# Query heads of a windowed attention: float16 parts of a scaled fold in place of float32r parts

## The chip, the core and the metric

The kernel runs on one core of a Trainium2 chip. The metric is the device time of one execution in microseconds. One execution was also taken by the hardware profiler; its rows are read below.

## The reference

The input x is 32 sequences of 256 tokens with 128 channels, 8192 tokens in all. Three residual steps follow one another. The first and the third add half of a feed-forward block (FFN) to x, and the second adds an attention block:

```
x = x + 0.5 * ffn(layernorm(x))
x = x + attention(layernorm(x))
x = x + 0.5 * ffn(layernorm(x))

ffn(y):        y_prev = y shifted by one token
               xr = mu_r*y + (1-mu_r)*y_prev ;  xk = mu_k*y + (1-mu_k)*y_prev
               sigmoid(xr @ W_r.T) * (relu(xk @ W_k.T)**2 @ W_v.T)
attention(z):  zn = rms_norm(z) * gamma ;  q, k, v = zn @ W_qkv    (16 heads of 64)
               scores = q k' / 8 in blocks of 32 queries against their own and the block before
               softmax, times v, times sigmoid(zn @ W_gates + b_gates), @ W_out
```

Since q and k enter only through q k', the kernel never makes them. With the 128 channels of z as rows, the score of a query and a key is z_key' gamma (W_k W_q') gamma z_query. The kernel multiplies W_k and W_q for every head once ("the fold", 128x128 a head), makes `t = fold' z_query` for each head, and then takes `z_key' t`. The values and the output weights are folded in the same way (`fold_vo`).

## The kernel before, in words

The tokens go through in 16 groups of 512 (four tiles of 128, one "quad" each). The work is a pipeline over slots: in slot s the attention of group s runs in four quads q = 0 to 3, while the first FFN runs for groups s+2 and s+3 and the second for groups s-2 and s-1. Every engine has its own instruction queue, written out by hand in this order; semaphores join them. There is no planner.

One quad on TensorE: scores of the next quad (`scores`, L552, 16 products with 32 columns of keys as weights); the softmax factor of this quad (L372); the output of the quad before (`output`, L379); the shift of the next quad's scores by their maxima (L576); four query heads for the next group (`folded_queries`, `query_head`, L322 to L327); FFN units; P times z (`products`, L396 with the high part of P and L401 with the low part); more FFN units, among them `ffn_k_split` (L290 to L293). In q = 3 the heads are those of group s+2, in q = 0 to 2 those of group s+1.

A query head is three float32r products of 128x512 that are summed in one PSUM bank: fold low part times z high part (L324), fold high times z low (L325), fold high times z high (L326). `zT_hi` and `zT_lo` are the two parts of the turned z of a group (`z_split`, L891, on VectorE at the end of q = 2). ScalarE copies each finished head to `t` (`query_out`, L633); the bank is needed again by `products`.

ScalarE in a quad: normalisations (q = 2, 3), `high` (L669), the two exponentials of the scores (L779), a key copy (`key_high`, L610, in q = 0 and q = 3), four query copies, other copies, the masks for the next scores (L761), four copies of U (L674). VectorE: maxima (L1124) to the shift rows (L1133), the products of P with the factor (`by_factor`, L910), the token mix (L876, L878), `low` (L914), `output_sum` (L918), the sums (L1143) to the factor rows (L1155). GpSimd (POOL) has few operations: token differences (L1208), squares (L1218), the low part of the FFN key input (`key_low`, L1213) and residual sums (L1224); each is put behind a semaphore of VectorE that says where in the quad it may begin. GpSimd's `key_low` of the first FFN waits for `output_sum` of q = 3 and is read by L293.

The prologue (L458) loads the weights, scales them by gamma on ScalarE (`scaled_weights`, L638), transposes them on TensorE (`transposed_weights`, L334), copies them out (`weights_out`, L642), folds them (`folded_qk`, L341), copies the fold's high part out on ScalarE (`folded_out`, L648) and takes the low part on VectorE (`fold_low`, L1008). `stay_awake` issues products with zeros (L269). Beside this, group 0 and group 1 go through the first FFN, and z of group 0 is made on VectorE (L990), turned on TensorE (`turn`, L275) and copied to `zT` on ScalarE (`turned_z`, L620).

Of the kernel before, what the change touches and what calls it, by code (L numbers as in the profile page):

```python
# [6 lines left out]
SEQ, WINDOW = 256, 32  # L7
GROUP = 512
# [41 lines left out]
def macaron(nc, x_in, gamma, w_qkv, w_gates, b_gates, w_out, w_r, w_k, w_v, mu_r, mu_k, consts, out):  # L50
# [8 lines left out]
    with ctx:  # L59
# [18 lines left out]
        fold_qk = [sb(n, [128, HEADS, 128], f32r) for n in ("fold_qk_hi", "fold_qk_lo")]  # L78
# [10 lines left out]
        zT_hi = sb("zT_hi", [128, GROUP], f32r)  # L89
        zT_lo = sb("zT_lo", [128, GROUP], f32r)  # L90
# [75 lines left out]
        s_khi, s_klo = ([sem(f"{n}{i + 1}") for i in range(2)] for n in ("s_khi", "s_klo"))  # L166
        s_link, s_store = sem("s_link"), sem("s_store")
# [88 lines left out]
        def _(pe):  # L256
# [72 lines left out]
            def transposed_weights(part):  # L329
                pe.wait_ge(s_scaled, part + 1)  # L330
# [127 lines left out]
            def prologue():  # L458
# [10 lines left out]
                stay_awake(0, 7)  # L469
                transposed_weights(0)  # L470
                ffn_k(7, 0, 0)
                ffn_r(6, 0, 0)
                transposed_weights(1)
                ffn_v(7, 0, 0)
                pe.wait_ge(s_trc, 5)
                folded_qk(0)
                folded_qk(1)
                turn(6, y[0], s_yTp[0], 2, s_y[0], s_yT[0])
# [28 lines left out]
            def slot(g, s, quads):  # L507
# [25 lines left out]
                def scores(q):  # L533
# [12 lines left out]
                    if q == 3:  # L546
                        pe.wait_ge(s_tev, HEADS * (g + 2))
                    for i in range(2):
# [41 lines left out]
        def _(act):  # L590
# [54 lines left out]
            def folded_out(hb):  # L645
                act.wait_ge(s_fold, hb + 1)
                for odd in range(2):
                    act.activation(fold_heads(fold_qk[0], odd, hb), fold_bank(2 * odd + hb), ACT.Copy  # L648
                                   ).then_inc(s_foldhi, 1)
# [61 lines left out]
            def prologue():  # L711
# [6 lines left out]
                scaled_weights(0)  # L718
                scaled_weights(1)
                weights_out(0)  # L720
                weights_out(1)
                relu(7, 0, 0)
                tanh(6, 0, 0)
                weights_out(2)
                weights_out(3)
# [91 lines left out]
        def _(dve):  # L817
# [19 lines left out]
            dve.memset(wg[:, HEADS:], 0.0)  # L837
            dve.memset(zeros[:, :], 0.0)
# [52 lines left out]
            def z_split(gg):  # L891
                dve.wait_ge(s_zT, gg + 1)
                together(link(dve.tensor_copy(zT_hi[:, :], zT[gg % 2][:, WINDOW:])))
                dve.tensor_tensor(zT_lo[:, :], zT[gg % 2][:, WINDOW:], zT_hi[:, :].bitcast(f32), ALU.subtract  # L894
# [91 lines left out]
            def prologue():  # L986
# [17 lines left out]
                def fold_low(n):  # L1004
# [3 lines left out]
                    dve.tensor_tensor(fold_heads(fold_qk[1], odd, hb), fold_bank(2 * odd + hb),  # L1008
                                      fold_heads(fold_qk[0], odd, hb).bitcast(f32), ALU.subtract).then_inc(s_foldlo, 1)
# [194 lines left out]
        def _(pool):  # L1204
# [22 lines left out]
            def slot(g, s, quads):  # L1227
# [21 lines left out]
                if group(s + 3):  # L1249
                    if group(s + 2):  # L1250
                        pool.wait_ge(s_zsplit, g + 3)
# [36 lines left out]
```

## Time and profile before

| what | value |
|---|---|
| median of 3 runs | 846.89 us (845.51 to 847.21) |
| profiled execution, its own time | 844.47 us |
| its span, first to last instruction | 842.7 us |
| mean granted TensorE clock | 0.995 |

The span is what the views of the profile divide. The profiled execution's own time holds 1.8 us around it. Busy times are sums of durations on one engine. Products overlap in TensorE's pipeline, so the distance between the starts of two of them is less than the duration of one. The chain of waits is followed back from the last instruction, and its pieces, in order of time, don't overlap.

### The profile page before, as it was taken

Reading aid. Unit: us, or ns where it says so; the run is one execution under the profiler, and the core shown is the slowest. Engines: PE = TensorE matmul, PEld = TensorE weight load, DVE = VectorE, ACT = ScalarE, POOL = GpSimd, SP = SyncE. Lnnn points to the kernel's source line nnn. Section 1 sums busy time; section 2 is a strip of 40 time slices with the busy share of each in tenths; the row PEclk is TensorE's granted clock in tenths of the full one; section 3 lists DMA queues with packets and bytes.
Section 4 is the critical chain, followed back from the end, with each engine's and each line's share of the span. In section 5 each row is a group of like instructions: output and inputs, shape, how many; then the busy total and the mean of one; then the engine's idle time right before and its main releaser. Section 6 shows DMA issues by size and latency. Waiting matters only on the chain.

```text
span 842.7 us, 17608 instructions
## 1 busy us (share of the span) xinstructions
PE 817.9 (97%) x6623; PEld 583.5 (69%) x6624; DVE 729.8 (87%) x2177; ACT 636.5 (76%) x1262; POOL 132.7 (16%) x118
## 2 busy tenths in 40 slices
PE   8989999999999999999999999999999999999886
PEld 5756667776776776776677677677667767766565
DVE  6888898888889988888998888899888888878987
ACT  5657779687777968778796977878697786867553
POOL 0010101212121121212112121121212112010101
PEclk9999999999999999999999999999999999999999
DMA  9200000000000000000000000000000000000001
GB/s 270 81 26 1 25 2 2 24 14 26 14 25 2 14 25 14 26 13 26 1 14 26 14 25 14 26 1 14 26 14 25 14 26 2 14 26 13 1 1 39
DMA packets 19300, 20.30 MB, mean 24 GB/s; under 512 B 2064, under 2 KB 13328, under 8 KB 19216
## 3 DMA queue, kind: packets, MB, share of 16 engines
q1 hardware_dynamic: 18640, 19.17, 7.3%
q8 instruction: 53, 0.87, 0.4%
q14 instruction: 31, 0.25, 0.1%
q10 hardware_dynamic: 576, 0.01, 0.0%
HBM read 6.85 MB, written 4.19 MB: 13 GB/s over the span
## 4 chain that ended last, share of the span: by engine, by line
PE 68%; DVE 18%; ACT 11%; issue 2%; DMA 0%; DVEq 0%; ACTq 0%
PE ps L379 19%; PE ps L552 10%; PE ps L300 6%; PE ps L396 5%; PE ps L324 5%; PE ps L326 5%; PE ps L325 5%; ACT t L633 4%; DVE m_half L1124 3%; ACT P_hi L669 3%; PE ps L576 2%; PE ps L401 2%; PE ps L372 2%; ACT P L779 2%; DVE shift_rows L1133 2%
## 5 line engine op out<-in xcount | busy, mean ns | idle before, releaser
L379 PEld LDWEIGHTS ps<-fold_vo,U 128*128 128x128 f32 x2048 | 237.8, 193 | 6.8 <-issue 3.5
L379 PE MATMUL ps<-fold_vo,U 128*128 128x128 f32 x2048 | 242.2, 277 | 0.1
L669 ACT ACTIVATE P_hi<-P 128x512 f16<-128x512 f32 x128 | 78.6, 631 | 119.6 <-DVE P L910 118.1
L633 ACT ACTIVATE t<-ps 128x512 f32<-128x512 f32 x256 | 140.1, 606 | 7.7 <-PE ps L326 2.7
L674 ACT ACTIVATE U<-ps 128x512 f32<-128x512 f32 x256 | 132.3, 616 | 15.8 <-PE ps L401 15.8
L1124 DVE TRANSPOSE_TENSOR_REDUCE m_half<-ps 128x16 f32<-128x512 f32 x128 | 89.3, 709 | 42.4 <-PE ps L552 34.8
L552 PE MATMUL ps<-t,zT 128*32 128x512 f32 x1024 | 123.1, 598 | 1.3 <-ACT ps L761 0.6
L324 PE MATMUL ps<-zT_hi,fold_qk_lo 128*128 128x512 f32 x256 | 101.2, 395 | 0.8 <-DVE zT_lo L894 0.8
L326 PE MATMUL ps<-zT_hi,fold_qk_hi 128*128 128x512 f32 x256 | 101.1, 395 | 0.0
L325 PE MATMUL ps<-zT_lo,fold_qk_hi 128*128 128x512 f32 x256 | 101.0, 394 | 0.0
L914 DVE TENSOR_TENSOR P_lo<-P,P_hi 128x1024 f16<-128x1024 f32 x64 | 78.0, 1219 | 23.7 <-ACT P_hi L669 23.7
L1143 DVE TRANSPOSE_TENSOR_REDUCE d_half<-P 128x16 f32<-128x512 f32 x128 | 82.8, 684 | 0.0
L910 DVE TENSOR_TENSOR P<-P,ps 128x512 f32<-128x512 f32 x128 | 81.7, 680 | 0.8 <-PE ps L372 0.8
L779 ACT ACTIVATE P<-ps 128x512 f32<-128x512 f32 x128 | 69.2, 593 | 14.8 <-PE ps L576 14.8
L761 ACT ACTIVATE ps<-cst 128x512 f32<-128x512 f32 x126 | 71.1, 612 | 0.0
L1208 POOL TENSOR_TENSOR xk<-yT 128x512 f32<-128x512 f32 x29 | 30.2, 1040 | 244.1 <-DVE zT_lo L894 145.7
L552 PEld LDWEIGHTS ps<-t,zT 128*32 128x32 f32 x1024 | 26.8, 109 | 58.5 <-issue 50.3
L1224 POOL TENSOR_TENSOR x<-x,tanh_r 128x512 f32<-128x512 f32 x28 | 36.6, 1306 | 189.2 <-DVE nbias L870 144.9
L1213 POOL TENSOR_TENSOR xk_lo<-xk,xk_hi 128x512 fp32r<-128x512 f32 x27 | 34.5, 1279 | 153.3 <-DVE x L918 153.3
L324 PEld LDWEIGHTS ps<-zT_hi,fold_qk_lo 128*128 128x128 f32 x256 | 48.5, 190 | 13.4 <-issue 1.0
L325 PEld LDWEIGHTS ps<-zT_lo,fold_qk_hi 128*128 128x128 f32 x256 | 48.4, 189 | 11.0
L326 PEld LDWEIGHTS ps<-zT_hi,fold_qk_hi 128*128 128x128 f32 x256 | 48.3, 189 | 10.7
(136 smaller groups left out, 1256.9 us busy)
## 6 DMA issues: line engine op xcount, KB each, us to landing
z_own<-z_parts SPq DMA_DIRECT2D x16, 256.0 KB, 2.3
out_dram<-x SPq DMA_DIRECT2D x15, 256.0 KB, 2.3
z_prev<-z_parts SPq DMA_DIRECT2D x16, 192.0 KB, 2.6
t<-in_L_attn_W_qkv_dram SPq DMA_DIRECT2D x3, 512.0 KB, 5.5
z_prev<-z_parts SPq DMA_DIRECT2D x16, 48.0 KB, 2.2
x<-in_L_attn_x_dram SPq DMA_DIRECT2D x2, 256.0 KB, 3.3
t<-in_L_attn_W_out_dram SPq DMA_DIRECT2D x1, 512.0 KB, 8.0
cst<-in_constants_dram SPq DMA_DIRECT2D x1, 280.0 KB, 5.8
```

The lines of the kernel that those rows point to most:

```text
L324: mm(ps[:, bank, :], fold_qk[1][:, h, :], zT_hi[:, :], start=True, stop=False)
L325: mm(ps[:, bank, :], fold_qk[0][:, h, :], zT_lo[:, :], start=False, stop=False)
L326: mm(ps[:, bank, :], fold_qk[0][:, h, :], zT_hi[:, :], start=False, stop=True).then_inc(s_t, 1)
L379: op = mm(ps[:, bank, 0:128], U[:, h, :, :].rearrange("p b q -> p (b q)"), fold_vo[:, h, :], start=(h == 0), stop=(h == HEADS - 1))
L552: op = mm(S[32 * j:32 * j + 32, i, :], zT[own][:, keys:keys + 32], t[own][:, :, 32 * b:32 * b + 32], start=False, stop=True, skip_group_ch ...
L633: act.activation(t[gg % 2][:, h, :], ps[:, bank, :], ACT.Copy).then_inc(s_tev, 1)
L669: act.activation(P_hi[:, i, :], P[quad % 2][:, i, :], ACT.Copy).then_inc(s_phi, 1)
L674: act.activation(U[:, :, b, :], prod(b).rearrange("p (h q) -> p h q", q=WINDOW), ACT.Copy).then_inc(s_uev, 1)
L779: act.activation(P[(q + 1) % 2][:, i, :], S[:, i, :], ACT.Exp).then_inc(s_exp, 1)
L910: dve.tensor_tensor(half, half, ps[:, bank, :], ALU.mult).then_inc(s_pn, 1)
L1124: op = dve.tensor_reduce(m_half[:, HEADS * i:HEADS * i + HEADS], S[:, i, :].rearrange("p (h n) -> p h n", n=32), AX.X, ALU.max, negate=Tru ...
L1143: op = dve.tensor_reduce(d_half[:, HEADS * i:HEADS * i + HEADS], P[(q + 1) % 2][:, i, :].rearrange("p (h n) -> p h n", n=32), AX.X, ALU.ad ...
```

## The change

`fold_qk` and `zT_hi`, `zT_lo` become float16. So that the fold's parts fit that type's range, the fold is scaled by one number that is worked out on the chip: ScalarE squares the folds and sums them (with gamma on the rows), TensorE adds over the partitions with a matrix of ones, and VectorE makes from it an approximate inverse root with the bit trick, times 2 to the 14th. `fold_rows` holds this number times gamma for each row, and takes gamma's place in the query and key weights, which are no longer scaled before they are transposed. `key_rows` holds the inverse number times gamma; GpSimd multiplies the turned z of each group (`zT`, the keys of the scores) by it in place, once the gates and the split have read it. TensorE waits for that before the scores of q = 3.

In the prologue TensorE's order changes: one run of seven zero products goes, both pairs of query and key weights are transposed at once, the first half of the fold comes ahead of the third FFN product, and the small product with ones follows the second half. ScalarE's squares stand ahead of the normalisation of group 1.

```diff
-        fold_qk = [sb(n, [128, HEADS, 128], f32r) for n in ("fold_qk_hi", "fold_qk_lo")]
+        fold_qk = [sb(n, [128, HEADS, 128], f16) for n in ("fold_qk_hi", "fold_qk_lo")]
+        squares = sb("squares", [128, 4])
+        ones = sb("ones", [128, 128])
+        square_sum, scale, unscale, fold_rows, key_rows = (
+            sb(n, [128, 1]) for n in ("square_sum", "scale", "unscale", "fold_rows", "key_rows"))
...
-        zT_hi = sb("zT_hi", [128, GROUP], f32r)
-        zT_lo = sb("zT_lo", [128, GROUP], f32r)
+        zT_hi = sb("zT_hi", [128, GROUP], f16)
+        zT_lo = sb("zT_lo", [128, GROUP], f16)
...
             def transposed_weights(part):
-                pe.wait_ge(s_scaled, part + 1)
+                if part < 2:
+                    pe.wait_ge(s_wqkv[part], 16)
+                else:
+                    pe.wait_ge(s_scaled, 1)
...
                 turn(6, y[0], s_yTp[0], 1, s_y[0], s_yT[0])
-                stay_awake(0, 7)
                 transposed_weights(0)
+                transposed_weights(1)
                 ffn_k(7, 0, 0)
                 ffn_r(6, 0, 0)
-                transposed_weights(1)
-                ffn_v(7, 0, 0)
                 pe.wait_ge(s_trc, 5)
                 folded_qk(0)
+                ffn_v(7, 0, 0)
                 folded_qk(1)
+                pe.wait_ge(s_squares, 4)
+                take(6)
+                mm(ps[:, 6, 0:4], ones[:, :], squares[:, :], start=True, stop=True).then_inc(s_squaresum, 1)
+                holder[6] = (s_scale, 1)
                 turn(6, y[0], s_yTp[0], 2, s_y[0], s_yT[0])
                 stay_awake(7, 5)
                 transposed_weights(2)
...
                     if q == 3:
                         pe.wait_ge(s_tev, HEADS * (g + 2))
+                        pe.wait_ge(s_keys, g + 2)
...
             def folded_out(hb):
                 act.wait_ge(s_fold, hb + 1)
+                act.wait_ge(s_scale, 1)
                 for odd in range(2):
-                    act.activation(fold_heads(fold_qk[0], odd, hb), fold_bank(2 * odd + hb), ACT.Copy
-                                   ).then_inc(s_foldhi, 1)
+                    act.activation(fold_heads(fold_qk[0], odd, hb), fold_bank(2 * odd + hb), ACT.Copy,
+                                   scale=fold_rows[:, 0:1]).then_inc(s_foldhi, 1)
+
+            def folded_squares(hb):
+                act.wait_ge(s_fold, hb + 1)
+                for odd in range(2):
+                    unread = (xr, xk, kact, tanh_r)[2 * hb + odd][1]
+                    act.activation(unread[:, :].rearrange("p (j c) -> p j c", c=128), fold_bank(2 * odd + hb), ACT.Square,
+                                   scale=gam[:, 0:1],
+                                   accum_out=squares[:, 2 * hb + odd:2 * hb + odd + 1]).then_inc(s_squares, 1)
...
                 act.wait_ge(s_gam, 16)
-                scaled_weights(0)
-                scaled_weights(1)
-                weights_out(0)
-                weights_out(1)
+                for b in range(4):
+                    weights_out(b)
                 relu(7, 0, 0)
                 tanh(6, 0, 0)
-                weights_out(2)
-                weights_out(3)
+                folded_squares(0)
+                folded_squares(1)
                 act.wait_ge(s_norm1, 1)
...
-                dve.tensor_tensor(zT_lo[:, :], zT[gg % 2][:, WINDOW:], zT_hi[:, :].bitcast(f32), ALU.subtract
+                dve.tensor_tensor(zT_lo[:, :], zT[gg % 2][:, WINDOW:], zT_hi[:, :], ALU.subtract
...
-                    dve.tensor_tensor(fold_heads(fold_qk[1], odd, hb), fold_bank(2 * odd + hb),
-                                      fold_heads(fold_qk[0], odd, hb).bitcast(f32), ALU.subtract).then_inc(s_foldlo, 1)
+                    dve.scalar_tensor_tensor(
+                        fold_heads(fold_qk[1], odd, hb), fold_bank(2 * odd + hb), fold_rows[:, 0:1],
+                        fold_heads(fold_qk[0], odd, hb), ALU.mult, ALU.subtract).then_inc(s_foldlo, 1)
...
                 together(link(aggregates(2)))
+                dve.wait_ge(s_gam, 16)
+                dve.wait_ge(s_squaresum, 1)
+                together(link(dve.tensor_reduce(square_sum[:, :], ps[:, 6, 0:4], AX.X, ALU.add)))
+                together(link(dve.tensor_scalar(scale[:, :].bitcast(i32), square_sum[:, :].bitcast(i32), -0.5,
+                                                float(0x5F3759DF + (14 << 23)), ALU.mult, ALU.add)))
+                dve.tensor_scalar(fold_rows[:, :], scale[:, :], gam[:, 0:1], None, ALU.mult).then_inc(s_scale, 1)
                 together(linked(scale_and_bias(8, 12)))
...
-                dve.wait_ge(s_gam, 16)
+                together(link(dve.reciprocal(unscale[:, :], scale[:, :])))
+                dve.tensor_scalar(key_rows[:, :], unscale[:, :], gam[:, 0:1], None, ALU.mult).then_inc(s_keyrows, 1)
...
+            def scaled_keys(gg):
+                pool.wait_ge(s_gp, gg + 1)
+                pool.wait_ge(s_zsplit, gg + 1)
+                keys = zT[gg % 2][:, WINDOW:]
+                pool.tensor_scalar(keys, keys, key_rows[:, 0:1], None, ALU.mult).then_inc(s_keys, 1)
...
                 if group(s + 3):
-                    if group(s + 2):
-                        pool.wait_ge(s_zsplit, g + 3)
+                    pool.wait_ge(s_zsplit, g + 3)
                     difference(0, g + 3)
+                if group(s + 2):
+                    pool.wait_ge(s_shiftrows, QUADS * g + 5)
+                    scaled_keys(g + 2)
+                if group(s + 3):
                     pool.wait_ge(s_outadd, QUADS * g + QUADS - 1)
                     key_low(0, g + 3)
...
             square(0, 1)
+            pool.wait_ge(s_keyrows, 1)
+            scaled_keys(0)
             pool.wait_ge(s_kp[0], 2)
             difference(0, 2)
+            scaled_keys(1)
             each_slot(slot)
```

## Rows read from the trace of the kernel before

**Rows 1.** The page: busy time of each engine, and the chain by engine.
```profile
PE 817.9 (97%) x6623; PEld 583.5 (69%) x6624; DVE 729.8 (87%) x2177; ACT 636.5 (76%) x1262; POOL 132.7 (16%) x118
...
PE 68%; DVE 18%; ACT 11%; issue 2%; DMA 0%; DVEq 0%; ACTq 0%
```

**Rows 2.** The chain of waits over the whole span, by line.
```profile
by line: PE ps L379 19.2%; PE ps L552 10.2%; PE ps L300 6.4%; PE ps L396 5.5%; PE ps L324 5.1%; PE ps L326 5.1%; PE ps L325 5.1%; ACT t L633 3.6%; DVE m_half L1124 2.9%; ACT P_hi L669 2.6%; PE ps L576 2.5%; PE ps L401 2.4%; PE ps L372 2.3%;
```

**Rows 3.** The chain in order of time, one period: start us, us, what.
```profile
431.42 1.92 PE ps L552 x16
...
438.02 0.23 PE ps L324
...
440.75 0.44 PE ps L275 x4
...
442.08 0.97 PE ps L396 x16
443.06 0.43 PE ps L401 x8
443.49 0.43 PE ps L290
...
450.23 0.46 PE ps L576 x2
450.70 0.23 PE ps L324
...
453.46 0.89 PE ps L300 x8
...
480.97 1.93 PE ps L552 x16
```

**Rows 4.** TensorE's timeline, prologue, products with zeros: start us, us, engine, line, operation.
```profile
6.60 2.11 PE L269 MATMUL ps<-zeros 128*128 128x512 bf16 x9
...
21.65 1.24 PE L269 MATMUL ps<-zeros 128*128 128x512 bf16 x5
```

**Rows 5.** The chain in a later q=0, through ScalarE.
```profile
746.15 0.24 PE ps L576
...
748.02 1.98 ACT t L633 x4
...
750.13 1.04 PE ps L396 x16
```

**Rows 6.** Timeline of VectorE and of POOL in the period of rows 3.
```profile
435.53 1.28 DVE L910 TENSOR_TENSOR P<-P,ps 128x512 f32<-128x512 f32 x2
...
448.41 1.28 DVE L910 TENSOR_TENSOR P<-P,ps 128x512 f32<-128x512 f32 x2
...
440.34 1.28 POOL L1213 TENSOR_TENSOR xk_lo<-xk,xk_hi 128x512 fp32r<-128x512 f32 x1 [6.92 <-DVE x L918]
...
448.56 1.04 POOL L1218 TENSOR_TENSOR kact<-kact 128x512 f32<-128x512 f32 x1 [3.88 <-DVE shift_rows L1133]
```

**Rows 7.** Timeline of the prologue, and two windows: stretch, engines' busy us, PEclk.
```profile
16.08 1.64 ACT L728 ACTIVATE y<-x,nbias,nscale 128x128 f32<-128x128 f32 x4
...
19.52 1.14 ACT L638 ACTIVATE t<-t,gam 128x1024 f32<-128x1024 f32 x1
20.56 1.07 ACT L648 ACTIVATE fold_qk_hi<-ps 128x512 fp32r<-128x512 f32 x2
...
16.29 2.06 PE L341 MATMUL ps<-t 64*128 64x128 f32 x32
...
23.38 0.66 PE L275 MATMUL ps<-cst,z 128*128 128x128 f32 x4 [0.49 <-DVE z L990]
...
19.22 0.38 DVE L849 BATCH_NORM_AGGREGATE mean_var<-stats 128x2 f32<-128x6 f32 x4
...
55.00:56.00 1.00, 0.00 (x0) 0.00 (x0) 0.93 (x4) 0.00 (x0) 0.00 (x0) 1.00 0.00 0
56.00:57.00 1.00, 0.96 (x2) 0.79 (x3) 1.00 (x2) 0.39 (x1) 0.94 (x1) 0.56 0.00 0
```

More of the change, by code:

```diff
@@ L166, in macaron @@
         s_khi, s_klo = ([sem(f"{n}{i + 1}") for i in range(2)] for n in ("s_khi", "s_klo"))
+        s_squares, s_squaresum, s_scale, s_keyrows, s_keys = (
+            sem(n) for n in ("s_squares", "s_squaresum", "s_scale", "s_keyrows", "s_keys"))
         s_link, s_store = sem("s_link"), sem("s_store")
@@ L837, in _ @@
             dve.memset(wg[:, HEADS:], 0.0)
+            dve.memset(ones[:, :], 1.0)
+            dve.memset(squares[:, :], 0.0)
             dve.memset(zeros[:, :], 0.0)
```

## The prediction

> **What bounds the kernel now.** I read the page's busy times and chain first, then the chain as a list in order of time, then the timeline of the prologue and of one period. TensorE is busy for 97% of the span and holds 68% of the chain [rows 1]; a busy TensorE can still be waiting, so the chain decides. By line, the three float32r products of a query head (L324, L325, L326) have 5.1% of the chain each [rows 2]: 15.3% of 842.7 us = 128.9 us is the most that faster query products can work on. The listed chain shows where they count: in the quads q=3, 0 and 1 TensorE follows TensorE from the scores on, while in q=2 the chain passes over VectorE to ScalarE, through four copies of query heads and two of the mask, and only then to the scores (L552) at 431.42 [rows 3]. One group is one such period, 431.42 to 480.97. What is saved on query products in q=2 is lost in that ScalarE chain; it isn't part of the 128.9 us.
>
> **The query products.** Twelve float32r products of 512 columns take 440.75 - 438.02 = 2.73 us in q=3 and 453.46 - 450.70 = 2.76 us in q=0 [rows 3], so 0.229 us a step. The change makes both operands float16. Nearest rows for a 16-bit step at the same granted clock: nine bfloat16 products of 128x512 with a weight load each take 2.11 us, five take 1.24 us [rows 4], so (2.11 - 1.24)/4 = 0.2175; and eight row-tiled float16 products, two rounds of four, take 0.43 us, 0.215 a round [rows 3]. I take 0.2165. The saving is 128.9 x (1 - 0.2165/0.229) = 7.0 us, or 0.15 us a quad over some 42 quads, and the heads of the prologue. Bounds: 0.215 gives 7.9 us; the far end is a step that doesn't shrink, 0 us.
>
> The Trainium skill ("TensorE: Matmul & The Clock Gate", Back-to-back issue gap) gives two figures for a 16-bit product of 512 columns: 215.7 ns when only products stand back to back, and some 131 ns sustained in a stream of weight load and product. The trace's stream of such pairs steps at 217.5 ns, beside the first. The second is a rival below.
>
> What is late next: in q=0 ScalarE has a key copy ahead of its four query copies. Where that chain ends last (a later quad), it is 750.13 - 746.39 = 3.74 us from the end of the first shift product to the first product with P [rows 5]. In q=0 of the period shown TensorE needs 454.35 - 450.46 = 3.89 us (450.23 plus half of 0.46; 453.46 plus 0.89) [rows 3]. So 0.15 us of cover is there, about the saving; and where ScalarE releases them, the sixteen products take 1.04 us and not the 0.97 of 442.08 [rows 3, 5]. That is 0.07 x 14 = 1 us if q=0 always tips. I take half: the gain is 6.5 us.
>
> **The multiplication on GpSimd.** Once a group POOL multiplies 128x512 float32 in place, behind VectorE's shift rows of q=3 and ahead of the key difference that waits for output_sum. The trace has no such one-input operation; nearest are two-input ones of the same size, 1.04 us (the square) and 1.28 us [rows 6]. I take 1.0 us, bounds 0.7 to 5 us. In the slot shown POOL is idle 6.92 us ahead of key_low at 440.34; the shift rows are written before VectorE's factor products begin at 435.53, which leaves 440.34 - 435.53 = 4.8 us of the wait as cover [rows 6]. So it costs 0 up to 4.8 us and its excess beyond. The new wait of TensorE for it stands ahead of the scores of q=3, a whole period after the multiplication: 0. POOL's difference ahead of it keeps its place.
>
> What VectorE does beside it is the second cover. In q=0 the square runs from 448.56 beside VectorE's products of P with a PSUM tile, and these take 1.28 us for two there as well as in q=3 without POOL [rows 6]: 0.
>
> The Trainium skill speaks against this placement ("GPSIMD Engine Reference", Specifications): the engine shares its SBUF interfaces with VectorE, in conflict where a VectorE instruction has two SBUF inputs. Next in VectorE's queue is the token mix, which has two. The rows above show only a PSUM input beside POOL; no row shows the other. By that rule the mix would start up to the multiplication's own length later, and the sum would stay: the mix's reader is the FFN product behind the turn of 440.75, some 4 us after those products of P end at 436.8 [rows 3, 6], and the mix itself is two instructions of 512 columns.
>
> Per group VectorE's split into zT_hi and zT_lo stays two instructions over the same 512 columns; nothing is added to its chain there: 0.
>
> **The prologue** pays. Two scalings of 1024 columns go from ScalarE (1.14 us each, as the third [rows 7]); ScalarE then waited for the key product, which waits for VectorE's mix, so this gives 0. Added on ScalarE: four squares of 128x512 from PSUM, by the fold copies 1.07/2 = 0.54 us each [rows 7], and 0 to 0.2 us each for the accumulator, which no row shows. Folding one half takes 2.06/2 = 1.03 us on TensorE; the weight transposes are now done before, so both halves together with the FFN product between them end earlier by the 0.9 us of those transposes, near 17.5 and not 18.35 [rows 7], the first half near 15.6. The last two squares end near 18.7 (19.1 with the accumulator). Only behind them come the four normalisations, 1.64 us, which ended at 17.72: now 20.35.
>
> Meanwhile the sum of squares needs a small product, about 0.3 us, near 19.1. VectorE is through with the aggregates at 19.60 [rows 7], so it hardly waits there; its three small operations cost about 0.2 us each, 0.6 us ahead of z. The new fold_rows are there near 20.2, so ScalarE's fold copies are not held by them. Behind the normalisations stand in ScalarE's queue: fold copies 1.07 to 21.45, the turned copy 0.55 to 22.0, the third scaling 1.14 to 23.15. That scaling ended at 20.66, so TensorE's third weight transposes begin 2.5 us later, at 23.2. After them in its queue: 0.93 us of transposes, five zero products (5 x 0.2175 = 1.1 [rows 4]), then the turn of z. That gives 25.2 against 23.38 [rows 7], where TensorE had waited 0.49 us for z. So the z path is 1.8 us later; z itself, 0.6 to 0.75 us later on VectorE, is covered.
>
> Then the clock. TensorE will stand nearly idle from 17.5 to 20.4. In the trace it does nothing from 55 to 56, and the granted clock goes from 1.00 (2.4 GHz) to 0.56 in the next microsecond [rows 7]. At 1.2 GHz the transposes and the zero products ahead of z, 2 us, would take up to 2 us more. I take 0.6 of that. Prologue: 1.8 + 0.6 = 2.4 us; bounds 1.5 us (no clock loss, squares a little shorter than the fold copies) to 4.5 us (accumulators and a full clock loss).
>
> **Sum**, against the profiled execution's 844.47 us (span 842.7, the rest lies around it): -6.5 + 2.4 = -4.1, so 840.4 us. The median of the runs is 846.89, 2.4 us above the profile; there the same -4.1 gives 842.8 us, and this is the prediction.
>
> **Rivals.**
> - Eaten by ScalarE and VectorE. ScalarE's query copies (4 in 1.98 us [rows 5]) and VectorE's chain catch up in q=0 and q=1, and only q=3 gains: 14 x 0.15 = 2.1 us, plus 0.7 in the prologue's heads, against 2.4: 846.5 us. For it: VectorE is busy for 87% [rows 1], and q=0 has only 0.15 us. Against it: q=1 has no key copy on ScalarE. 16%.
> - Slower: a change of type on TensorE costs. After the float16 products at 443.06 the first float32r product takes 0.43 and not 0.23 us [rows 3], 0.20 more. If it is the type, each quad's float16 heads pay that once at their end and perhaps at their start: 42 x (0.20 - 0.15) + 2.4 = +4.5 us, or 851.4 (with both ends 860). It decides from 0.09 us a quad. Against it: those products are row-tiled, so the step may belong to the tiling. 10%. The same sign, at +2.4 to +4.5 us, would have a float16 step that stays at 0.229: 4%.
> - The multiplication is far dearer than 4.8 us: at 7 us, 2.2 us less what TensorE has in hand, over 14 groups up to 20 us. Nothing in the trace speaks for it. 2%.
> - More gain: the step is 0.215, q=0 never tips, no clock is lost: -7.9 + 1.8 = -6.1, 840.8; or less than that by 2 us where periods close up. 13%.
> - The page's 131 ns: a head would leave TensorE in 0.39 us, ScalarE's copies (0.5 us each) would bound the quads, and by the chain of rows 5 about 0.15 in q=0 and 0.65 in q=1 and q=3 could go, 14 x 1.45 = 20 us: 829 us. The 2.11 us for nine speaks against it. 1%.
>
> **How the numbers follow.** The forecast as told holds 54%, its own range 840.3 to 845.6. 0.2% (1.7 us, about what the measurement can tell) sets the bounds at 845.2 and 848.6. Faster: 50 of the forecast's 54, the 14 of the last two, 3 of the eaten gain: 67%. Same: 4, 12 and 2 of the step that stays: 18%. Slower: 15%. The range that leaves out under 2 in 10: 839.0 to 848.4.
>
> **What would show it.** In the profile after: L324 to L326 step at 0.216 us, with their weight loads hidden as now; the chain's distance from the first query product to the product behind the twelfth is 2.60 us; one POOL multiplication of about 1 us a group, and key_low still released by output_sum; z's turn near 25 us, and a granted clock under 1.00 near 20 to 24 us. The first steady scores of a slot then stand 2.4 us later at the beginning and 4 us earlier by the end. I am wrong if the FFN product behind the query heads starts with 0.1 us or more of a gap, or if q=0 and q=1 wait for ScalarE's copies in every slot.

## The result, and the profile after

The changed kernel takes 843.48 us in the median of 20 runs (842.1 to 846.68), the kernel before beside it 846.64 us (844.76 to 847.52). The ratio of all these runs, which is not that of the two medians, is 0.9978, 95% interval 0.9968 to 0.9988: 1.9 us faster (1.0 to 2.7), where 4.1 were forecast. The medians alone stand 3.2 us apart, for the runs of the two kernels scatter over 4.6 and 2.8 us. The median lies within 0.7 us of the forecast and inside its range; that is in part the luck of this scatter, as the gain by the ratio is less than half of the one forecast. The profiled execution of the changed kernel took 844.48 us, span 842.7 us, the same as the one before (844.47). So the two profiles show a change that moved several microseconds in both directions and ended at zero. They are not typical of their kernels: the one before lies 2.2 us under its kernel's median, the one after 1.0 us above.

The page after, busy time of each engine and the chain by engine (compare [rows 1]):

```profile
PE 810.4 (96%) x6618; PEld 513.0 (61%) x6619; DVE 732.2 (87%) x2184; ACT 636.4 (76%) x1268; POOL 157.6 (19%) x134
...
PE 55%; DVE 30%; ACT 13%; issue 2%; DMA 0%; DVEq 0%; ACTq 0%
```

TensorE has 7.5 us less to do and its weight loads 70 us less; VectorE's share of the chain rises from 18% to 30%. Where the time went is read from one event that both kernels have in every quad, the start of the scores. Each row of this table is a start taken from TensorE's timeline (us):

| start of the scores | before | after | difference |
|---|---|---|---|
| first of all | 43.66 | 46.78 | +3.12 |
| a q=3 in the middle | 431.42 | 431.68 | +0.26 |
| the next q=0 | 444.31 | 444.43 | +0.12 |
| the next q=1 | 456.58 | 456.62 | +0.04 |
| the next q=2 | 469.07 | 468.94 | -0.13 |
| the next q=3 | 480.97 | 480.85 | -0.12 |
| last of all | 805.80 | 803.52 | -2.28 |
| last product's start | 838.72 | 838.72 | 0 |

In this pair of executions the prologue costs 3.12 us, the quads give 5.40, and the tail behind the last scores takes 2.28 back. A slot gains 0.14 in q=3, 0.08 in q=0, 0.17 in q=1 and nothing in q=2, 0.38 in all.

The chain after, in order of time, same period as in [rows 3]: start us, us, what.

```profile
431.68 1.92 PE ps L567 x16
...
438.27 0.23 PE ps L331
438.50 0.22 PE ps L332
438.72 0.22 PE ps L333
...
440.88 0.44 PE ps L282 x4
...
453.43 0.89 PE ps L307 x8
454.32 1.05 PE ps L407 x16
...
456.69 1.90 PE ps L567 x16
458.59 0.02 issue
458.61 0.73 DVE m_half L1157
```

Twelve float16 products take 440.88 - 438.27 = 2.61 us in q=3, 0.2175 a step. In q=0 the products with P now take 1.05 us and not 0.97, the mark of a release by ScalarE [rows 5]; the gain of q=0 is the same small one in all full slots (12.19 to 12.21 us from its scores to the next, 12.27 before). And in q=1 the chain passes from the scores straight to VectorE.

VectorE and POOL in that period, then POOL's operations over the whole span (instructions' busy us, mean ns, idle before them):

```profile
435.96 1.56 POOL L1249 TENSOR_SCALAR zT<-zT,key_rows 128x512 f32<-128x512 f32 x1 [2.29 <-DVE shift_rows L1166]
440.59 1.27 POOL L1253 TENSOR_TENSOR xk_lo<-xk,xk_hi 128x512 fp32r<-128x512 f32 x1 [3.07 <-DVE x L942]
...
436.97 0.75 DVE L900 SCALAR_TENSOR_TENSOR xr<-xk,mu,yT 128x512 f32<-128x512 f32 x1
437.63 0.74 DVE L902 SCALAR_TENSOR_TENSOR xk<-xk,mu,yT 128x512 f32<-128x512 f32 x1
```
```profile
L1249 POOL TENSOR_SCALAR zT<-zT,key_rows 128x512 f32<-128x512 f32 x16 | 25.0, 1565 | 44.0 <-DVE shift_rows L1166 42.1 <-issue 1.9
```

The multiplication takes 1.56 us, dearer than the two-input operations of [rows 6], and POOL still waits 3.07 us behind it for VectorE. The first mix instruction of VectorE runs beside its last 0.55 us and takes 0.75 us, against 0.74 for the second, which runs alone.

The prologue's timeline after, ScalarE and then TensorE (compare [rows 7]):

```profile
15.96 0.69 ACT L671 ACTIVATE xr<-ps,gam 128x512 f32<-128x512 f32 x1 [0.50 <-PE ps L352]
16.54 0.19 ACT L671 ACTIVATION_READ_ACCUMULATOR xr<-ps,gam 128x1 f32 x1
...
18.14 0.69 ACT L671 ACTIVATE kact<-ps,gam 128x512 f32<-128x512 f32 x1 [0.73 <-PE ps L352]
...
19.48 1.64 ACT L750 ACTIVATE y<-x,nbias,nscale 128x128 f32<-128x128 f32 x4
...
22.63 1.15 ACT L653 ACTIVATE t<-t,gam 128x1024 f32<-128x1024 f32 x1
...
14.75 1.16 PE L352 MATMUL ps<-t 64*128 64x128 f32 x16
15.84 1.16 PE L307 MATMUL ps<-ffn_wT,kact 128*128 128x128 f32 x8
16.93 1.16 PE L352 MATMUL ps<-t 64*128 64x128 f32 x16
...
22.20 1.91 PE L276 MATMUL ps<-zeros 128*128 128x512 bf16 x4 [0.22 <-issue]
23.91 1.54 PE L345 MATMUL ps<-cst,t 128*128 128x128 f32 x8
...
26.37 0.60 PE L282 MATMUL ps<-cst,z 128*128 128x128 f32 x4
```

The window of the prologue with the lowest clock: stretch, engines' busy us, granted clock, DMA share, GB/s.

```profile
22.00:24.00 2.00, 1.80 (x5) 0.63 (x5) 1.76 (x10) 2.00 (x4) 0.00 (x0) 0.50 1.05 292
```

A square costs ScalarE 0.69 us and a read of the accumulator of 0.19 behind it. The normalisation starts at 19.48 and not at 16.08; the granted clock is 0.50 (1.2 GHz) from 22 to 24, where the four zero products take 1.91 us; z is turned at 26.37 and not at 23.38.

The tail on TensorE, before and then after. Each has three gaps in which it waits for VectorE; behind a gap come 32 output products or FFN products.

```profile
817.20 0.73 PE L372 MATMUL ps<-factor_rows,blocks_r 128*128 128x512 f32 x1 [2.89 <-DVE factor_rows L1155]
817.72 5.16 PE L379 MATMUL ps<-fold_vo,U 128*128 128x128 f32 x32
...
825.91 0.44 PE L413 MATMUL ps<-cst,y 128*128 128x128 f32 x2 [1.03 <-DVE y L935]
826.46 3.84 PE L379 MATMUL ps<-fold_vo,U 128*128 128x128 f32 x32
...
835.21 0.44 PE L413 MATMUL ps<-cst,y 128*128 128x128 f32 x2 [2.28 <-DVE y L935]
835.49 1.06 PE L300 MATMUL ps<-ffn_wT,kact 128*128 128x128 f32 x8
```
```profile
814.92 0.50 PE L383 MATMUL ps<-factor_rows,blocks_r 128*128 128x512 f32 x1 [2.90 <-DVE factor_rows L1188]
815.26 3.73 PE L390 MATMUL ps<-fold_vo,U 128*128 128x128 f32 x32
...
823.40 0.49 PE L424 MATMUL ps<-cst,y 128*128 128x128 f32 x2 [2.42 <-DVE y L959]
823.69 5.42 PE L390 MATMUL ps<-fold_vo,U 128*128 128x128 f32 x32
...
834.03 0.69 PE L424 MATMUL ps<-cst,y 128*128 128x128 f32 x2 [2.29 <-DVE y L959]
834.52 1.91 PE L307 MATMUL ps<-ffn_wT,kact 128*128 128x128 f32 x8
```

Three windows with the granted clock (0.50 in each), the first before, the other two after:

```profile
818.00:820.00 2.00, 2.00 (x11) 2.00 (x11) 1.86 (x7) 1.23 (x2) 0.00 (x0) 0.50 0.00 0
```
```profile
824.00:826.00 2.00, 2.00 (x11) 2.00 (x11) 1.93 (x5) 0.31 (x1) 0.00 (x0) 0.50 0.01 4
834.00:836.00 2.00, 1.97 (x9) 1.97 (x10) 0.79 (x2) 0.38 (x1) 0.00 (x0) 0.50 0.00 0
```

Before, the clock falls in the first gap: 32 output products take 5.16 us instead of 3.7, but the next wait, for y, is then 1.03 us and not 2.42, so VectorE's chain hides most of it. After, the clock stays up there and falls behind the second and the third gap. There nothing hides the slow products (5.42, and 1.91 for 1.06): the third wait is as long behind them (2.29 us) as it was before (2.28).

### The profile page after: what moved, and what is told of

The parts are those of the page before. It is cut to its first block, busy times and chain, and to the rows that moved or that the text cites. A ratio compares the mean times of both kernels' runs of the same rounds, so it can differ in the third digit from the quotient of the medians.

```text
span 842.7 us, 17647 instructions
## 1 busy us (share of the span) xinstructions
PE 810.4 (96%) x6618; PEld 513.0 (61%) x6619; DVE 732.2 (87%) x2184; ACT 636.4 (76%) x1268; POOL 157.6 (19%) x134
## 4 chain that ended last, share of the span: by engine, by line
PE 55%; DVE 30%; ACT 13%; issue 2%; DMA 0%; DVEq 0%; ACTq 0%
PE ps L390 15%; PE ps L567 10%; ACT P_hi L693 4%; PE ps L407 4%; PE ps L307 4%; DVE m_half L1157 4%; ACT t L648 4%; PE ps L331 4%; PE ps L332 4%; PE ps L333 4%; DVE shift_rows L1166 3%; DVE d_half L1176 2%; DVE P_lo L938 2%; DVE P L934 2%; PE ps L591 2%; ACT P L801 2%
## 5 line engine op out<-in xcount | busy, mean ns | idle before, releaser
L331 PE MATMUL ps<-zT_hi,fold_qk_lo 128*128 128x512 f16 x256 | 98.2, 384 | 0.8 <-DVE zT_lo L918 0.8
L332 PE MATMUL ps<-zT_lo,fold_qk_hi 128*128 128x512 f16 x256 | 97.5, 381 | 0.0
L333 PE MATMUL ps<-zT_hi,fold_qk_hi 128*128 128x512 f16 x256 | 97.4, 380 | 0.0
L407 PE MATMUL ps<-P_hi,z_own 32*128 32x512 f16 x512 | 50.4, 378 | 6.5 <-ACT t L648 4.6
L1258 POOL TENSOR_TENSOR kact<-kact 128x512 f32<-128x512 f32 x30 | 31.2, 1042 | 112.9 <-DVE shift_rows L1166 95.0
L331 PEld LDWEIGHTS ps<-zT_hi,fold_qk_lo 128*128 128x128 f16 x256 | 25.1, 98 | 41.6 <-issue 18.2
```

The lines of the kernel that those rows point to most:

```text
L331: mm(ps[:, bank, :], fold_qk[1][:, h, :], zT_hi[:, :], start=True, stop=False)
L332: mm(ps[:, bank, :], fold_qk[0][:, h, :], zT_lo[:, :], start=False, stop=False)
L333: mm(ps[:, bank, :], fold_qk[0][:, h, :], zT_hi[:, :], start=False, stop=True).then_inc(s_t, 1)
```

## The experiments

The theory: float16 steps give 5.4 us, the key multiplication costs nothing, ScalarE's squares and the clock they let fall cost the prologue 3.1 us, and the tail's clock takes the rest back. Rivals: the type itself is not what gains; POOL's multiplication costs through VectorE; the tail costs both kernels alike. Each kernel ran beside the kernel before on the same chip; not all ran on one chip.

**float32r parts.** The whole change, but the parts keep their type.

```diff
-        fold_qk = [sb(n, [128, HEADS, 128], f16) for n in ("fold_qk_hi", "fold_qk_lo")]
+        fold_qk = [sb(n, [128, HEADS, 128], f32r) for n in ("fold_qk_hi", "fold_qk_lo")]
```
(and `zT_hi`, `zT_lo` alike)

> The changed kernel with float32r parts again: scale, squares, new prologue order and GpSimd's key multiplication stay, the query products step as before. Theory A (the change is a steady gain of 5.4 us against a prologue 3.1 us later; the multiplication costs nothing): the scores of every slot stand 3.1 us later than before from the first to the last, and the time is 2.5 to 4 us above the kernel before, ratio 1.003 to 1.0047. Rival B (the multiplication or its wait costs within the slots): the distance to the kernel before grows from slot to slot, by 0.1 us a slot or more, and the ratio is over 1.005. Rival C (the prologue's delay is made up later): ratio 1.000 to 1.002.

Measured: 851.0 us, ratio 1.0059 (1.0044 to 1.0075). The first scores come 3.61 us late, the last 4.65: without float16 all that the change adds is a loss. The loss also grows along the slots, and by more than these two ends show, for this execution was spared the clock fall near 58 us in the first slot (11.14 us from scores to scores, 12.16 before). A full slot takes 0.14 us more than before: 0.07 in q=3, 0.05 in q=0, 0.02 in q=1. That is the sign of rival B (over 0.1 us a slot, a ratio over 1.005); two of the runs below show that the multiplication is not what does it.

**float16 parts alone.** The kernel before with the types of the parts changed, with no scale and no multiplication.

```diff
-        zT_hi = sb("zT_hi", [128, GROUP], f32r)
+        zT_hi = sb("zT_hi", [128, GROUP], f16)
```
(and `zT_lo`, `fold_qk`)

> The kernel before with float16 parts of the unscaled fold (the low parts then lose digits) and nothing else of the change: no scale, no squares, no key multiplication, the old prologue. Theory A: no delay ahead of the first scores (within 0.3 us of the kernel before), then 0.38 us less in each full slot as in the changed kernel (0.12 in q=3, 0.08 in q=0, 0.17 in q=1, 0 in q=2), about 5.4 us by the last scores; ratio 0.9925 to 0.9945. Rival B (the multiplication eats part of the gain in the changed kernel): more than 0.42 us a slot, ratio under 0.992. Rival D (what the query products save is given back in the last slot): ratio over 0.996.

Measured: 839.63 us, ratio 0.9929 (0.9913 to 0.9944). The first scores come 0.33 us late, the last 6.07 early; the four distances between scores in a slot are those of the changed kernel, within 0.01 us. Of the 6.4 gained in between, 1.0 is a clock fall near 58 us, in the first slot, that this execution was spared (11.13 us from scores to scores, 12.16 before); 5.4 are the steps. This is theory A. By the ratio the runs gain 6.0 us, though the tail of the profiled one, 35.27 us, is as dear as the changed kernel's (table below).

**No key multiplication.** POOL's multiplication and TensorE's wait for it are left out of the changed kernel.

```diff
-                if group(s + 2):
-                    pool.wait_ge(s_shiftrows, QUADS * g + 5)
-                    scaled_keys(g + 2)
```

> The changed kernel without GpSimd's key multiplication and TensorE's wait for it; the scores then stay scaled. Theory A: the same time as the changed kernel, ratio to the kernel before 0.996 to 0.999, and q=3 and q=0 keep their 12.76 and 12.20 us from scores to scores. Rival B (GpSimd and VectorE hinder one another): q=0 or q=3 shortens by 0.05 us or more, VectorE's mix beside it gets shorter than 0.746 us, and the ratio falls by 0.001 or more.

Measured: 843.99 us, ratio 0.9977 (0.9967 to 0.9988), against 0.9978 with it. The last scores come 2.36 us early (2.28 with it). The multiplication costs 0.1 us or nothing, and nothing in the slots: from the first scores to the last both kernels take 756.74 us. The 0.08 us lie ahead of the first scores. There one multiplication of the changed kernel does meet VectorE:

```profile
36.25 1.56 POOL L1249 TENSOR_SCALAR zT<-zT,key_rows 128x512 f32<-128x512 f32 x1 [1.89 <-issue]
36.52 0.95 DVE L1025 TENSOR_TENSOR x<-x,tanh_r 128x512 f32<-128x512 f32 x1
```

This residual sum has two SBUF inputs and begins 0.27 us behind POOL's instruction. It takes 0.95 us; without the multiplication it takes 0.69, as in the kernel before; whether the 0.08 us come from that is not shown. In the quads the mix begins 1.01 us behind the multiplication's start, and no delay is seen.

**Zero products in the tail, on both kernels.** The same three runs of zero products stand in the three gaps, once in the changed kernel and once in the one before.

```diff
+                stay_awake(7, 12)
                 factor(7, last)
...
+                stay_awake(1, 10)
                 turn_half(1, 0)
...
+                stay_awake(5, 9)
                 turn_half(5, 1)
```

> The changed kernel with 12, 10 and 9 products with zeros in three idle stretches of TensorE behind the last quad. Theory E (the changed kernel reaches the last scores 2.3 us earlier than before and loses it again when the granted clock falls in those stretches; which run loses how much varies): the granted clock stays at 1.00 there, the runs lie closer together than the 4.6 us (842.1 to 846.7) of the changed kernel, and the time is near its lowest, 841 to 843 us, ratio 0.995 to 0.997. Rival F (the end is long for another reason, such as the order of its chain): the same spread and ratio as the changed kernel, 0.9978.

> The kernel before, with the same zero products of TensorE in its tail as the changed kernel had in the experiment before (12, 10 and 9). In its profile the clock fell in one stretch of the tail only, 817 to 820 us, where 32 output products took 4.96 us against 3.73 at full clock, about 1.2 us. If the end took from the change what the steady stretch had gained (the changed kernel falls into more half-clock stretches there than the kernel before), the zero products are worth less here than the 3 us that they gave the changed kernel: 1 to 1.5 us, ratio about 0.9985, 844.5 us, and the change is then worth 3.5 to 4 us with the end covered on both sides. Rival: the end costs both kernels alike; then the ratio is about 0.9965, 843 us, and the change is worth no more than 2 us whatever the end does.

Measured: the changed kernel takes 840.89 us, ratio 0.9941 (0.9925 to 0.9956), a little less than theory E expected; the kernel before 844.45 us, ratio 0.9989 (0.9981 to 0.9998). The zero products, a cover for the gaps, give the changed kernel 3.1 us over its own 0.9978 (0.0037 of 846) and the kernel before 0.9. With the end covered on both sides the change is worth 0.9941/0.9989 = 0.9952, 4.1 us; the far ends of the two intervals leave 2.1 to 6.2. That the cover is worth 2.2 us more to the changed kernel is only just clear: 0.5 to 3.9, an estimate from the three intervals, taken as independent. The 2.28 us by which the profiled execution led at its last scores lie at the lower end of 2.1 to 6.2; the clock falls ahead of the tail, in the prologue and near 58 us (1.0 us), come in some executions and not in others. Two executions of each covered kernel had a mean granted clock of 1.000, so next to no fall anywhere: 839.93 and 840.07 us changed, 843.25 and 843.43 before. There the change is worth 3.3 us. In the profiles the second gap of the changed kernel and what follows now look so:

```profile
822.22 2.32 PE L276 MATMUL ps<-zeros 128*128 128x512 bf16 x10
824.80 0.44 PE L424 MATMUL ps<-cst,y 128*128 128x128 f32 x2 [0.26 <-DVE y L962]
825.09 3.81 PE L390 MATMUL ps<-fold_vo,U 128*128 128x128 f32 x32
...
834.08 1.06 PE L307 MATMUL ps<-ffn_wT,kact 128*128 128x128 f32 x8
```

From the last scores to the last product's start, in the profiled executions of all kernels:

| tail | kernels | us |
|---|---|---|
| covered | the four with zero products there | 32.39 to 32.41 |
| clock falls in the first gap | before; small tensors last | 32.92, 32.94 |
| in the second alone | float32r parts with small tensors last; zero products in the prologue | 33.88, 33.89 |
| in the second and the third | after, float32r parts, float16 alone, no key multiplication, one square | 35.01 to 35.27 |

Both types appear in the lower rows, so the type of the query products doesn't choose the gap. What does is not settled: a profile shows one execution, and the runs of both kernels scatter by the steps of this table. Nor is it shown that the changed kernel takes the dearer rows more often. The mean granted clock of all its runs is 0.991, against 0.994 in the kernel before, but it is 0.994 too in the changed kernel with its prologue covered (the next run) and 0.995 with float16 alone. So, as far as these few runs tell, what the change loses in clock goes for the larger part with its prologue.

**Ten zero products in the prologue.** Where TensorE waits for the squares (six) and for the normalised tile (four).

```diff
+                stay_awake(7, 6)
                 pe.wait_ge(s_squares, 4)
...
+                stay_awake(7, 4)
                 turn(6, y[0], s_yTp[0], 2, s_y[0], s_yT[0])
```

> The changed kernel with ten zero products more in its prologue, where TensorE waited 1.55 us for the squares (six of them) and 1.15 us for the normalised tile (four); nothing else is touched. In the changed kernel the clock fell to 0.50 there at 22 to 24 us: four zero products took 1.91 us, the eight weight transposes 1.54, and the first scores came 3.1 us late. If about 1.0 us of the 3.1 is that clock and 2.0 the longer chain of ScalarE, the clock stays at 1.00, the turn of the first z tile comes at 25.3 to 25.5 us instead of 26.37, the first scores 2.0 to 2.2 us after those of the kernel before, and the time is about 842.5 us, ratio 0.997. Rival: the loss is the chain alone (the slow products lie beside ScalarE's scaling): then the z turn stays past 26 us and the first scores at +2.8 or more.

Measured: 842.94 us, ratio 0.9966 (0.9954 to 0.9979); the first scores are 2.58 us late, between the two expectations. The clock is at 1.00 up to the tail, so the clock's share is 3.12 - 2.58 = 0.54 us, and 2.58 are the rest, mostly the longer chain. (0.2 of it stands already at the first turn of y, at 9.05 us for 8.84; with float16 alone, whose prologue is the old one, that turn came at 9.43, so it is scatter between executions.)

```profile
18.01 1.47 PE L276 MATMUL ps<-zeros 128*128 128x512 bf16 x6
...
23.83 1.09 PE L345 MATMUL ps<-cst,t 128*128 128x128 f32 x8 [0.93 <-ACT t L655]
...
25.84 0.60 PE L282 MATMUL ps<-cst,z 128*128 128x128 f32 x4
```

The transposes take 1.09 us instead of 1.54 but still begin at 23.83, for they wait for ScalarE's scaling: most of what the clock lost lay beside that wait. (Later in this execution, near 58 us, a clock fall is also absent, worth another 0.9 us.)

**One square.** The scale from one of the four fold banks; the fold copies go behind the scaling. Not shown in the cut: the sum goes to another bank, the start constant is adapted, and VectorE's three small operations for the scale are threaded into its chain for z.

```diff
-                for odd in range(2):
+                for odd in range(1):
                     unread = (xr, xk, kact, tanh_r)[2 * hb + odd][1]
...
                 folded_squares(0)
-                folded_squares(1)
...
-                folded_out(0)
                 act.wait_ge(s_mix[0], 1)
                 turned(6, 0, 1)
                 scaled_weights(2)
+                folded_out(0)
                 folded_out(1)
```

> The changed kernel with a shorter way to the scale: one square over one of the four banks of the fold instead of four (ScalarE 0.7 + 0.2 us each), the constant of the start adapted, the two folded copies put behind the turned copy and the last weight scaling. It leaves the steady stretch and the end as they are. If the prologue's loss of 3.1 us at the first scores is ScalarE's four squares and their sum ahead of the normalisation, the first scores come 0.5 to 1 us after those of the kernel before, and the time is about 841.3 us (ratio 0.9945). Rival: the loss is the wait for the scale itself (sum over partitions, reduction, start constant, copies) and the half clock behind it: then the first scores stay 2 us or more late and the time is above 842.5 (ratio 0.996 or more).

Measured: 841.82 us, ratio 0.9954 (0.9942 to 0.9967), by the first theory. The first scores are 0.55 us late.

```profile
16.67 1.64 ACT L749 ACTIVATE y<-x,nbias,nscale 128x128 f32<-128x128 f32 x4
...
23.76 0.66 PE L282 MATMUL ps<-cst,z 128*128 128x128 f32 x4 [0.78 <-DVE z L1013]
```

The normalisation starts 0.59 us later than before the change and no longer 3.40, z is turned 0.38 late, and the clock stays at 1.00 up to 56 us. So the prologue's loss hangs on ScalarE's squares and what follows from them, and it can be bought back. What the fewer squares, the later copies and the threaded operations are each worth was not separated; the normalisation starts 2.81 us earlier than in the changed kernel, which only the fewer squares can do, as the other two stand behind it.

**One square and zero products in the first slot and the tail; then with the small tensors allocated last.**

```diff
+                    if (s, q) == (0, 0):
+                        stay_awake(7, 9)
                     if scored(s, q):
```

> One square as in the run before, the zero products in the tail, and nine zero products in the first slot ahead of the wait for the shift rows, where the clock fell to 0.50 at 60 to 62 us. If prologue, gap and end add up: 2.3 of the prologue, about 1 of the gap, about 3 of the end off 843.5, 837.5 us, ratio 0.990. Rival: the zero products and the earlier start take from each other (a gap that opens somewhere else drops the clock again): 840 or more.

> The fastest version so far (one square, zero products in the first slot and in the tail) with the small tensors allocated last. If the addresses are nothing to the float16 kernel, its ratio is that of the version before within 0.1%: 0.992 to 0.994, last scores at -5.8 us. Rival: 1 us less, 0.991 to 0.992.

Measured: 839.24 us, ratio 0.9929 (0.9916 to 0.9942), and 838.58 us, 0.9922 (0.9909 to 0.9935): the fastest versions, about 0.5% faster than the changed kernel and 0.7% faster than the kernel before. The expected 837.5 was missed because I took the whole cost of one profiled execution off a median whose runs don't all pay it; besides, three of the six runs had a mean clock of 0.997 or 0.998 and took 840.07 to 840.9, the other three 838.29 to 838.4. In the profiles the parts add up: span 836.4, 6.3 us under the changed kernel's, from 2.6 of the prologue (first scores +0.51 for +3.12), 0.9 of the first slot (11.13 us for 12.02 between scores) and 2.8 of the tail (32.39 for 35.20).

**The small tensors last.** The loss of 0.14 us a slot with float32r parts was open; the expectations below call it 0.07, as they leave out the spared clock fall. The seven new tensors stand ahead of most others, so all these lie at other addresses; here they are allocated last, with float32r parts and with float16.

```diff
-        squares = sb("squares", [128, 4])
...
         tanh_r = [sb(f"tanh_r{i}", [128, GROUP]) for i in range(2)]
+        squares = sb("squares", [128, 4])
```

> The first experiment (scale, squares and key multiplication, with the parts kept in float32r) with the seven small new tensors allocated last instead of ahead of the others, so that all other tensors lie where the kernel before has them. There the first experiment lost a further 0.07 us a group slot on top of its prologue, its 12 query steps taking 2.81 us against 2.76 to 2.78 before. If the shifted addresses do that, the steady loss is gone: last scores +3.6 us as the first ones, about 849.7 us, ratio 1.0045. Rival: it is the key multiplication or the scaled values; then the steps stay at 2.81 us and the last scores at +4.6, 850.9 us, ratio 1.006.

> The changed kernel with its seven small new tensors allocated last, so that all others but those behind the smaller float16 fold lie as if the new ones were not there. With float32r parts this place took away a loss of 0.07 us a slot (12 query steps 2.77 us instead of 2.81). If the float16 steps suffer as little from the shifted addresses as their 2.61 us in both float16 kernels says, nothing changes: last scores -2.3 us, ratio 0.9975 to 0.998. Rival: the addresses cost the changed kernel too, in other work than the query steps: last scores at -3.3 us and a ratio of 0.9965.

Measured: with float32r 849.16 us, ratio 1.0044 (1.0029 to 1.0059); the first scores +2.75 (this execution was spared the clock fall in the prologue), the last +2.69, no growth. The ratios of the two float32r versions don't tell them apart, their slots do. With float16 843.37 us, 0.9978 (0.9964 to 0.9991), nothing gained. TensorE's timeline with float32r, the first of twelve steps and the product behind them, small tensors first and then last:

```profile
454.30 0.40 PE L331 MATMUL ps<-zT_hi,fold_qk_lo 128*128 128x512 f32 x1
...
457.11 1.05 PE L307 MATMUL ps<-ffn_wT,kact 128*128 128x128 f32 x8
```
```profile
453.32 0.40 PE L331 MATMUL ps<-zT_hi,fold_qk_lo 128*128 128x512 f32 x1
...
456.09 1.05 PE L307 MATMUL ps<-ffn_wT,kact 128*128 128x128 f32 x8
```

2.81 us against 2.77 (2.76 before), three times a slot on the chain: the float32r steps depend a little on where the operands lie, the float16 ones (2.61 in every version) don't. Neither values nor multiplication do it.

## Why the prediction was right or wrong

- **The query products: right.** 0.2175 us a step, where 0.2165 was taken; 2.61 us for twelve, where 2.60 was announced. In the Trainium skill ("TensorE: Matmul & The Clock Gate", Back-to-back issue gap) the sustained 131 ns would have given twelve in 1.57 us; the trace of this kernel disagrees, in every quad.
- **What is late next: nearly right.** q=0 tips over to ScalarE and gains 0.08 us, not 0.15, in every full slot: the whole 0.07, where I took half of it. 5.40 us came in the quads; my -6.5 holds 0.7 for heads of the prologue, by the first rival's sum, so 5.8 was forecast for the quads. The heads of the prologue gave nothing: with the clock held the first one starts 2.40 us late (28.31 for 25.91) and the first scores 2.58. Between them TensorE now waits 0.53 us for VectorE's mix and 0.60 for its z, where it waited 0.15 us before: what the heads save becomes idle time.
- **The key multiplication: size wrong, cost right.** 1.56 us, where 1.0 was taken and 0.7 to 5 allowed; hidden, as said, with 3.07 us of the wait left. The mix beside its end is not delayed (0.75 us against 0.74), and leaving the multiplication out moves nothing in the slots. The Trainium skill's rule of the shared SBUF interfaces ("GPSIMD Engine Reference", Specifications) shows elsewhere: the trace agrees with it in the prologue, where the residual sum with two SBUF inputs takes 0.95 us beside the multiplication and 0.69 without it.
- **The prologue: right mechanism, one term mis-sized.** Clock: 0.54 us, 0.6 taken. Chain: 2.58 us, 1.8 taken. The step that failed is the end of the fold: "both halves ... near 17.5 and not 18.35". I took the transposes' whole 0.9 us off. In the trace after, the first half begins at 14.75, where these transposes began at 14.43 (0.2 of that is the late start above), and the halves with the FFN product between them take 3.34 us, where the FFN product and the undivided fold took 3.04. They end at 18.09: 0.26 us earlier, not 0.9. ScalarE waits 0.73 us for the second half, its squares step at 0.67 us with the accumulator's read, and the normalisation starts at 19.48 where 20.35 - 1.64 = 18.71 was worked out. From there on all is 0.6 to 0.8 late: scaling 22.63 for 22.0, z turned at 25.84 (clock held) for 25.2.
- **The end: a term put at nothing.** The sum had no term for what lies behind the last scores, as if an earlier start there were an earlier end. In the profiles it is worth 35.20 - 32.92 = 2.28 us, all that was left at that point; by the ratios with and without cover, 3.1 us in the changed kernel against 0.9 before. Waits of 2.89, 1.03 and 2.28 us stand in the tail of the trace before, and [rows 7] showed what a wait does to the clock: a term with bounds was to be had from them.

In the profiled executions -4.1 became 0 in three steps: 0.7 from the prologue's gross cost, 1.1 from the quads and the prologue's heads, 2.3 from the tail. Over all runs -1.9 is left of it. The first two steps, 1.8 us, are nearly all that is missing there; what remains for the tail and for the scatter of the clock is 0.4 us, give or take 0.9. By the covers the tail's part is 2.2 us (0.5 to 3.9). So the failed steps that are shown are two mis-sized terms ahead of the last scores, the prologue's cost (3.12 us for 2.4, by its chain) and the gain (5.40 for 6.5, above all the heads of the prologue); the missing term for the end is shown in the profiled pair, and its size over all runs stays open. The executions with a clock of 1.000 point the same way: the change is worth 3.3 us in them, where the sum without its 0.6 for the clock has 4.7. That the covered pair gives the forecast's 4.1 is luck and no proof of its sum: the two misses ahead of the tail are in the profiles, and the interval of that pair is wide enough to hold them.

## What to carry to other kernels

A change that is paid in the prologue and earned in the loop can be lost again in the tail: follow one repeated event (here the start of the scores) from the first to the last and then to the end, and price each idle gap of TensorE on that way, for one in which the clock fell cost 0.5 to 1.5 us here. Cover such gaps on both sides before two versions are compared, and set one profiled execution beside the scatter of all runs before a loss is called the kernel's own. And before a calculation of a constant goes into a prologue, ask how much of it is needed: one square instead of four, with the copies moved behind, bought back 2.6 of 3.1 us.

## What the runs showed of the hardware that was not expected

- A one-input operation of POOL over 128x512 float32 with a scalar for each partition took 1.565 us, more than a two-input one (1.04 for the square, 1.27 for `key_low`).
- Beside that operation a VectorE sum with two SBUF inputs took 0.95 us for 0.69 when it began 0.27 us behind it, and a mix with two SBUF inputs was not delayed when it began 1.01 us behind it.
- An accumulating ScalarE instruction is two: 0.69 us and a read of 0.19 to 0.20 us, a step of 0.67 us for each of a pair.
- float16 weight loads take 98 to 99 ns against 189 to 190 for float32r in the same three lines, off the chain in both. float32r steps took 0.234 or 0.231 us depending on where the tensors lie.
- The same wait of TensorE (2.9 us, in the tail's first gap) is followed by a fall of the clock in one execution and by none in another.
